# The seam between the expert tiles and the attention: logits, exponentials and one bias in another order

## What was changed

The first half of unit 0's logits is computed ahead of the last tile's products, and the first half of unit 1's right after them, ahead of unit 0's second half. The exponential of the first goes ahead of the last but one tile's relu on ScalarE, that of the second ahead of the last tile's relu. The numbering of the exponentials follows (logit_no). On VectorE the last tile's bias goes ahead of the laying out of batch 1's last maxima, and the register load of its expert ahead of the last maxima. The jobs of batch 3's keys and queries and of batch 1's last maxima change places in units 0 to 5, and probs lies in another place of the memory, since it is written while the last tile's weights are in use.

```diff
--- before.py
+++ after.py
@@ -153,9 +153,9 @@
         q_t1 = sb("q_t1", [P, G, N], F32R)
         k_t2 = sb("k_t2", [P, G, N], F32R)
         q_t2 = sb("q_t2", [P, G, N], F32R)
+        probs = sb("probs", [P, 2, HG, N], F32)
         k_t3 = sb("k_t3", [P, G, N], F32R)
         q_t3 = sb("q_t3", [P, G, N], F32R)
-        probs = sb("probs", [P, 2, HG, N], F32)
         o_t = sb("o_t", [P, N], F32R)
         acc = sb("acc", [P, NT, D], F32)
         lay = [lay_0, lay_1, lay_2]
@@ -234,7 +234,7 @@
 
         def unit_jobs(b, u):
 
-            plan = {(0, 0): [("max", 1, 1)], (0, 1): [("k", 3, 0)], (0, 2): [("k", 3, 1)], (0, 3): [("q", 3, 0)], (0, 4): [("q", 3, 1)],
+            plan = {(0, 0): [("k", 3, 0)], (0, 1): [("max", 1, 1)], (0, 2): [("k", 3, 1)], (0, 4): [("q", 3, 0)], (0, 5): [("q", 3, 1)],
                     (1, 0): [("max", 2, 0)], (2, 0): [("max", 2, 1)], (2, 5): [("max", 3, 0)], (3, 2): [("max", 3, 1)]}.get((b, u), [])
             last = {2: [("o", b - 1, 1)], 3: [("turn", b - 1, 0)], 4: [("out", b - 1, 0)], 5: [("out", b - 1, 1)],
                     6: [("out", b - 1, 2)], 7: [("out", b - 1, 3)]}.get(u, [])
@@ -319,6 +319,10 @@
         def wait_tail(eng, kind, part):
 
             eng.wait_ge(misc_filled, len(misc_no) + TAIL.index((kind, part)) + 1)
+
+        def logit_no(n, half):
+
+            return {(0, 0): 1, (1, 0): 2, (0, 1): 3}.get((n, half), 2 * n + half + 1)
 
         def logit_pair(half):
 
@@ -690,9 +694,23 @@
                     dst = o_t[:]
                 act.activation(dst, ring_bank(job), ACT.Copy).then_inc(freed_by_act, 1)
 
+            def exponentials(n, half):
+                act.wait_ge(logits_ready, logit_no(n, half))
+                if n == 0 and half == 0:
+
+                    act.wait_ge(y_made, FREE_1)
+                if half == 0 and n >= 2:
+
+                    act.wait_ge(pv_done, n - 1)
+                act.activation(probs[:, n % 2, 2 * half:2 * half + 2, :], logit_pair(half), ACT.Exp).then_inc(exp_done, 1)
+
             for n in range(NS + 1):
                 if n < NS:
                     rows_high(n)
+                if n == NS - 1:
+                    exponentials(0, 0)
+                if n == NS:
+                    exponentials(1, 0)
                 if n >= 1:
                     relu(n - 1)
                     for job in tile_jobs(n - 1):
@@ -709,12 +727,9 @@
                 for u in range(2 * HG):
                     n = 2 * HG * b + u
                     for half in range(2):
-                        act.wait_ge(logits_ready, 2 * n + half + 1)
-                        if half == 0 and n >= 2:
-
-                            act.wait_ge(pv_done, n - 1)
-                        act.activation(probs[:, n % 2, 2 * half:2 * half + 2, :], logit_pair(half), ACT.Exp).then_inc(exp_done, 1)
-                        if half == 0:
+                        if half == 1 or n >= 2:
+                            exponentials(n, half)
+                        if half == (n == 0):
                             for job in unit_jobs(b, u):
                                 if job[0] in KEPT:
                                     keep(*job)
@@ -938,7 +953,8 @@
                 if n < NS:
                     rows_low(n)
                 if n >= 1:
-                    e = dve.value_load(expert_i[0:1, n - 1:n], min_val=0, max_val=NE - 1)
+                    if n < NS:
+                        e = dve.value_load(expert_i[0:1, n - 1:n], min_val=0, max_val=NE - 1)
                     dve.wait_ge(y_made, n)
                     if n > 4:
 
@@ -947,10 +963,13 @@
                                       ALU.add).then_inc(y_biased, 1)
                     if NW + 2 + n < 2 * NE:
                         late_low(NW + 2 + n)
+                    if n == NS - 1:
+                        e = dve.value_load(expert_i[0:1, n:n + 1], min_val=0, max_val=NE - 1)
                     for item in tile_maxima(n - 1):
                         maximum(item)
-                        if item == group_scores[item[1], item[2] // HG][-1]:
+                        if item == group_scores[item[1], item[2] // HG][-1] and n < NS - 1:
                             lay_max(item[1], item[2] // HG)
+            lay_max(1, 1)
 
             def lay_o(b, g):
 
@@ -1118,7 +1137,7 @@
                 g, kt = divmod(u, QT)
                 n = 2 * HG * b + u
                 if n >= 1:
-                    pe.wait_ge(exp_done, 2 * n + half - 1)
+                    pe.wait_ge(exp_done, logit_no(n - 1, half))
                 elif half == 1:
                     pe.wait_ge(y_biased, NS)
                 if half == 0 and n >= 1:
@@ -1136,7 +1155,7 @@
 
                 g, kt = divmod(u, QT)
                 n = 2 * HG * b + u
-                pe.wait_ge(exp_done, 2 * (n + 1))
+                pe.wait_ge(exp_done, logit_no(n, 1))
                 if n == 0:
                     wait_kept(pe, [item for item in ring if in_bank[item] == RING][-1])
                 elif kt == 0:
@@ -1192,6 +1211,8 @@
                     turn_rows(n + 1)
                 pe.wait_ge(rows_hi, n + 1)
                 pe.wait_ge(rows_lo, n + 1)
+                if n == NS - 1:
+                    logits(0, 0, 0)
                 if n >= 2:
                     pe.wait_ge(y_biased, n - 1)
                 if n < NE:
@@ -1211,11 +1232,11 @@
                     fill(*job)
 
 
-            pe.wait_ge(rows_lo, NS)
             for b in range(B):
                 for u in range(2 * HG):
                     n = 2 * HG * b + u
-                    logits(b, u, 0)
+                    if n != 1:
+                        logits(*divmod(max(n, 1), 2 * HG), 0)
                     for item in half_scores[2 * n]:
                         scores(item)
                     for job in unit_jobs(b, u):
```

## The computation

```python
qk = (x @ Wqk_w.T + Wqk_b).reshape(b, n, H, E, 2)        # H = 8 heads of E = 8
q, k = qk[..., 0], qk[..., 1];  v = x @ Wv_w.T + Wv_b
attn = softmax(einsum('bhqd,bhkd->bhqk', q, k)) / HEAD_DIM ** 0.5
out = einsum('bhsl,bhlv->bhsv', attn, v) @ Wo_w.T + Wo_b

_, top_idx = top_k(x @ W_gate + b_gate, 2)                # 8 experts, 2 of them a token
y_all = relu(einsum('bsd,edh->bseh', x, W_e) + b_e)
y = take_along_axis(y_all, top_idx).mean(over the two)
```

## The kernel as it stood

| what | value |
|---|---|
| time, median of 3 runs | 312.27 us (311.08 to 313.07) |
| the profiled execution | 312.22 us, its span 310.0 us |
| TensorE matmul busy | 289.7 us (93%) |
| VectorE busy | 215.7 us (70%) |
| ScalarE busy | 166.9 us (54%) |
| GpSimd busy | 193.7 us (62%) |
| exponentials (L716) | 64, 1035 ns each |
| logits products (L1132) | 128, 500 ns each |
| copies out of the ring (L691) at the seam | 0.59 us each |
| share of the chain that ended last | PE 68%, POOL 8%, DVE 7%, ACT 5% |

### Profiler output for the unedited kernel

One profiled execution on the slowest core, in us unless ns is written; L12 is line 12 of the kernel. 1 busy time (PEld: TensorE's weight loads), 2 busy tenths in 40 slices (PEclk: granted clock), 3 DMA queues, 4 the chain that ended last, 5 costly groups with the idle time before them and its releaser, 6 DMA issues.

```text
span 310.0 us, 5491 instructions
## 1 busy us (share of the span) xinstructions
PE 289.7 (93%) x1711; PEld 193.6 (62%) x1711; DVE 215.7 (70%) x442; ACT 166.9 (54%) x250; POOL 193.7 (62%) x212
## 2 busy tenths in 40 slices
PE   7886999998999999999999999998899999999983
PEld 2475888886887777777777777785333333333322
DVE  3897876972874667876777787666468897885144
ACT  0668885721434222334332224442899978869950
POOL 4278792048998665699658865435648888885000
PEclk9999999959999999999999999999799999999998
DMA  7799999815254445444544455411799999999323
GB/s 222 244 395 368 308 309 392 340 34 170 97 175 134 140 147 160 136 131 142 172 136 135 138 171 151 122 70 68 260 276 265 141 209 209 145 231 176 83 82 135
DMA packets 29403, 57.50 MB, mean 185 GB/s; under 512 B 4928, under 2 KB 5056, under 8 KB 29248
## 3 DMA queue, kind: packets, MB, share of 16 engines
q1 hardware_dynamic: 19264, 37.49, 33.9%
q0 software_dynamic: 7728, 18.62, 29.0%
q10 hardware_dynamic: 2384, 1.04, 1.2%
HBM read 38.52 MB, written 18.61 MB: 184 GB/s over the span
## 4 chain that ended last, share of the span: by engine, by line
PE 68%; POOL 8%; DVE 7%; ACT 5%; issue 5%; DMA 3%; ACTq 2%; DVEq 0%; POOLq 0%
PE ps_l L1205 28%; PE ps_o L1145 7%; PE ps_l L1060 6%; PE ps_l L1132 6%; PE ps_l L1183 5%; POOL row_in L527 4%; DVE row_max L925 4%; ACT probs L716 3%; DMA xn_rows<-row_mid 3%; PE ps_r L1114 3%; PE ps_r L1153 3%; PE ps_r L1090 2%; POOL row_mid L543 2%; PE ps_l L1045 2%; PE ps_l L1170 1%
## 5 line engine op out<-in xcount | busy, mean ns | idle before, releaser
L1205 PE MATMUL ps_l<-w_split,t_hi 128*128 x312 | 100.1, 402 | 1.2 <-ACT t_hi L668 1.2
L925 DVE TENSOR_REDUCE row_max<-ps_r 128x1 f32<-128x512 f32 x112 | 73.1, 683 | 13.0 <-PE ps_r L1114 10.1
L673 ACT ACTIVATE row_mid<-row_mid 128x512 f32<-128x512 f32 x39 | 24.7, 632 | 93.9 <-DVE row_mid L946 91.9
L543 POOL TENSOR_TENSOR row_mid<-row_mid,bias_o 128x512 f32<-128x512 f32 x39 | 51.0, 1308 | 35.9 <-ACT row_mid L673 35.5
L716 ACT ACTIVATE probs<-ps_l 128x1024 f32<-128x1024 f32 x64 | 64.2, 1035 | 10.8 <-PE ps_l L1132 8.2
L1205 PEld LDWEIGHTS ps_l<-w_split,t_hi 128*128 128x128 f32 x312 | 55.8, 188 | 11.3 <-issue 1.5
L1205 PE MATMUL ps_l<-w_split,t_lo 128*128 x156 | 61.2, 393 | 0.0
L576 POOL DMA_INDIRECT acc<-expert_rows,slots_i x32 | 49.8, 1556 | 15.7 <-issue 8.8
L527 POOL DMA_INDIRECT row_in<-xn_rows,gather_i x39 | 40.7, 1044 | 23.8 <-DVE gather_i L890 17.4
L946 DVE TENSOR_TENSOR row_mid<-ps_l,bias_e 128x512 f32<-128x512 f32 x39 | 27.0, 692 | 33.9 <-PE ps_l L1205 32.2
L1132 PEld LDWEIGHTS ps_l<-q_t,k_t 32*128 32x128 f32 x128 | 11.8, 183 | 37.1 <-ACT probs L716 19.7
(11 more groups left out here) (175 smaller groups left out, 420.1 us busy)
## 6 DMA issues: line engine op xcount, KB each, us to landing
expert_rows<-row_mid SPq DMA_DIRECT2D x39, 256.0 KB, 2.0
w_split<-in_L_ffn_W_e_dram SPq DMA_DIRECT2D x8, 512.0 KB, 6.7
xn_rows<-row_mid SPq DMA_DIRECT2D x16, 256.0 KB, 6.6
w_split<-in_L_ffn_W_e_dram SPq DMA_DIRECT2D x4, 1024.0 KB, 9.3
acc<-in_L_attn_x_dram SPq DMA_DIRECT2D x16, 256.0 KB, 4.5
out_dram<-res SPq DMA_DIRECT2D x16, 256.0 KB
row_in<-in_L_attn_x_dram SPq DMA_DIRECT2D x8, 256.0 KB, 5.4
w_split<-in_L_attn_x_dram SPq DMA_DIRECT2D x8, 256.0 KB, 10.0
```

The costliest lines, as they stand in the source:

```text
L543: pool.tensor_tensor(row_mid[:, n % 4, :], row_mid[:, n % 4, :], bias_o[:], ALU.add).then_inc(y_done, 1)
L925: dve.tensor_reduce(row_max[:, b % 2, h, i:i + 1], ring_bank(item), AX.X, ALU.max).then_inc(freed_by_dve, 1)
L1205: mm = pe.matmul(ps_y[:, n % 2, :], a[:, n % 2, ks], rhs, start=(k == 0), stop=(k == 3 * KC - 1))
```

## On the chip

The edit saved 0.59% of the run time.

The changed kernel takes 309.96 us in the median of 20 runs (308.33 to 314.35), the kernel before 312.23 us in as many (310.49 to 316.11). The ratio is 0.9941, with a 95% interval from 0.9917 to 0.9964: 1.8 us less (1.1 to 2.6). Ratios and intervals are formed from the fast runs alone and are not the quotients of the medians over all runs, which lie 2.3 us apart here. A second comparison gave 309.67 against 312.94 us, ratio 0.9904 (0.9868 to 0.9941): 3.0 us less (1.8 to 4.1). The profiled execution took 309.99 us.

The account below looks back on a forecast made before the run. No engine was taken as full at the handover; later ScalarE sets the pace (9.32 of 10.00 us busy). Unit 2's 1.7 us lead was carried to the end: 312.3 - 1.7 = 310.6 us, range 309.2 to 312.3.

Parts of the forecast that it names:

- No work goes away; one exponential moves under the last tile's products.: At the handover from expert tiles to attention: the work stays, and one exponential (1.0 us) runs under the last tile's products.
- The last bias comes about 0.4 us earlier.: Last expert tile: its products end near 214.8 us, where the bias can start, some 0.4 us earlier than 215.35.
- The last exponential of unit 1 ends 1.0 us sooner.: ScalarE behind the last tile: relu, exponential, two copies and exponential end near 220.3 us, before near 221.3.
- Unit 2 starts 1.7 us sooner, as unit 0's values no longer queue behind unit 1's logits.: Unit 2's first exponential, needing unit 0's values: at 220.5 us instead of 222.33; 1.0 to 1.9 us earlier, say 1.7.
- The gain reaches the end.: Units after unit 2: each hangs on the one before, so the 1.7 us should last to the end.
- Were the clock's dip to shrink, up to another microsecond comes back.: Granted clock, 0.73 from 220 to 225 us: a smaller dip would return up to another microsecond, outside the sum.
- The way to the other side: units 1 to 5 wait for the copies, VectorE's maxima hold units 8 to 13.: Attention units: copies and later maxima delay 1 to 5, 8 to 13 stay put, longer clock dip: 313 us; no separate chance.

## Looking back

### Why the prediction was right

**The main cause.** The kernel is faster because unit 0's second exponential starts 1.1 us sooner behind the expert tiles: 5.14 us behind the start of the last but one tile's bias (the mark, from which times are counted here; those above 200 us are the profile's own), instead of 6.27. It stood behind the last bias, the relu, unit 0's first exponential and a copy; now the first exponential runs beneath the last tile's products and the copies come after. At full clock, unit 0's values, which need it, start 0.7 us sooner (7.11 against 7.78), unit 2 0.8 us sooner (8.63 against 9.45) and unit 7 1.1 us sooner (20.95 against 22.03); for the kernel before this is the trace in which six unread products kept the clock at full. Where the clock was down for 3.4 us, unit 7 came 1.3 us sooner (22.10 against 23.36). The last 0.3 us, between units 2 and 7, go with the other order of the copies: unit 3, now without one, takes 1.82 us instead of 2.72, unit 5, now with one, 2.28 instead of 1.81, and unit 2 2.72 instead of 2.56. It was not tested by itself, but at full clock the two kernels with the old order (with the unread products, with the last bias alone moved) need 12.58 and 12.57 us from unit 2 to unit 7, the two with the new one (the changed kernel, and the same with only the first exponential early) 12.32 and 12.38. From unit 7 to the end it is 75.0 or 75.1 us in all five traces whose clock is full from 298 to 306 us, two of before and three with changes, so the whole head start reaches the end.

Most of this can be had with the bias alone: moved ahead of the laying out in the kernel before, and nothing else, it brings unit 2 to 8.55 and unit 7 to 21.12. By its median that kernel gained less than the changed one beside it, though (311.43 and 309.67 us, for 312.94), and the traces' 0.2 us at unit 7 don't explain it.

**The second part is the clock.** Two traces of the kernel before both show TensorE's granted clock down right behind the seam (0.92 and 0.73, 0.78 and 0.54 in the two 5 us windows from 215 us); of two traces of the changed one, one does (0.81 and 0.85) and one does not. It costs 1.2 us in the changed kernel (unit 7 at 22.10 against 20.95) and 1.3 us in the one before, where the six unread products in TensorE's waits kept it full and alone lowered the median from 312.23 to 310.48 us. Over the whole run, a mean clock of 0.987 or more was had by 2 of the 60 runs of the kernel before that the later comparisons recorded, by 10 of 30 of the changed kernel and by 6 of 10 of that with the unread products. Runs of equal mean clock still differ: from 0.979 to 0.984 the median is 311.74 us in 17 runs of before and 309.91 us in 10 of the changed kernel. So, as an estimate, up to 1.8 us are the order's, where the traces show 1.1 to 1.3 us. The mean does not tell where the clock fell, and it falls in other places too, so how the 1.8 us by which the kernel is faster (3.0 us in a second comparison) divide between order and clock is argued, not shown.

The prediction was 310.6 us (309.2 to 312.3), within 1% at 0.83; measured 309.96 us. The way of the gain was right, but that the number came out so near is in part luck: the lead at unit 2 was taken too large, two gains were left out (between units 2 and 7, and how close ScalarE's instructions start), and the clock, which was no term of the sum, fell less often. Point by point:

- *No work goes away; one exponential moves under the last tile's products.* Right: busy times are equal to 0.3 us on every engine, and that exponential starts 0.3 us behind the mark.
- *The last bias comes about 0.4 us earlier.* It came 0.25 us earlier (3.37 for 3.63). Its new place is no part of the gain at the seam: in the changed kernel with the bias put back behind the laying out of the maxima, it still started at 3.37, and every exponential of units 0 and 1 at the same time. The bias's place and the early logits shorten the same wait, so they don't add: alone in the kernel before, the bias came at 2.72 and was worth 0.9 us.
- *The last exponential of unit 1 ends 1.0 us sooner.* Its start moved from 8.55 to 7.00, 1.55 us sooner: under-sized. The six instructions from unit 1's first exponential on were added up by their durations, near 4.9 us; in the trace they take 4.35 us (from 214.36 to 218.71), as the next instruction starts 0.90 us behind the start of an exponential of 1.02 us and 0.48 us behind that of a copy of 0.60 us.
- *Unit 2 starts 1.7 us sooner, as unit 0's values no longer queue behind unit 1's logits.* This step was wrong. They do queue: in the changed kernel unit 0's second exponential ends at 216.82, logits of unit 1 run from 216.87 and a score from 217.36, as soon as the copy of keys ahead of it is done, and the values start at 217.78. That is 1.98 us behind the exponential's start, where it was 1.68 before, and at full clock 1.97 against 1.52. Unit 2 came 1.1 us sooner in the traces with the lower clock (9.50 for 10.61) and 0.8 us at full clock (8.63 against 9.45), so 1.7 us was 0.6 to 0.9 us too large for this step, and 0.4 to 0.6 us for what the order gave at unit 7.
- *The gain reaches the end.* Right: where the clock is full in the tail, it is 75.0 us from unit 7 to the end before and 75.1 us after.
- *Were the clock's dip to shrink, up to another microsecond comes back.* Right in kind: one dip at the seam is worth 1.2 to 1.3 us in the traces. It stood outside the sum, and it may have made up for the term that was too large. The Trainium skill (TensorE: Matmul & The Clock Gate, Terms) puts the penalty of throttled time at that time x (1 - K/N), at half clock half of it; by that rule the 3.4 us at the seam would cost, as an estimate, 1.7 us. The traces show less, 1.2 to 1.3 us, and the measurement decides; that part of the slowed work lay beside ScalarE's is the likely reason, and not shown.
- *The way to the other side: units 1 to 5 wait for the copies, VectorE's maxima hold units 8 to 13.* It did not come: the moved copies widened the lead from 0.8 us at unit 2 to 1.1 us at unit 7, which the prediction had not counted.

### What to carry to other kernels

Where one stage hands over to the next, look for the one instruction that the next stage's second step waits for, and take out of its row what can run beneath the products of the old stage; but two moves that shorten the same wait count once, and a further job put ahead can delay that instruction again (with one early exponential instead of two it started at 4.66 instead of 5.14). Compare traces from a mark just ahead of the change and at the same granted clock: here three places where the clock may fall (between 60 and 80 us, at the seam, in the tail) moved the span by 1 us or more each, as much as the change itself. TensorE's short waits at a handover (0.6 and 1.07 us here) may cost time by way of the clock though another engine sets the pace, and a few unread products in them can give it back: 1.3 us at unit 7 here.

### What the runs showed of the hardware

- Two executions of one program differ in where the clock falls. In the 7 us from the mark on TensorE was busy for 6.28 us, at a clock of 1.00, in both traces of the changed kernel; in the 4 us behind them the clock was 0.57 in one and 1.00 in the other, TensorE busy throughout. So how busy TensorE was there does not tell the two apart. In all four traces in which it fell at the seam, it did so between 7 and 8 us behind the mark, after waits of TensorE of at most 1.07 us. The Trainium skill (TensorE: Matmul & The Clock Gate, What's actually happening) says that activity releases the throttle; the kernel before with six unread products in those waits, at 1.00 behind the seam, agrees, by one trace and a lower median.
- A fall in the tail, from 298 to 306 us, took 1.2 us in each of three traces (76.2 or 76.3 us from unit 7 to the end, for 75.0 or 75.1); all three had the full clock at the seam.
- A VectorE instruction on 128x16 elements took 0.85 us before (from 213.64 us, GpSimd's addition running from 213.16 to 214.46) and 0.17 us after; with the bias put back in the changed kernel, another of 0.19 us took 1.17 us, from 213.81 to 214.98, while GpSimd's addition ran from 213.61 to 214.92. Each slow one overlaps a GpSimd addition and ends with it. The Trainium skill (SBUF — State Buffer, SBUF: two separate sides) has a port pair that the two engines share as an exclusive lock, in VectorE's two-port modes or where VectorE has two inputs in SBUF and GpSimd reads SBUF; the one that comes later is blocked until the other's instruction is done. The second row has two inputs, and both agree in their ends; whether the first, with one input, ran in such a mode no trace here shows. The 0.68 us of the first are a part of why the last bias was late before: it starts behind this laying out, and with the bias ahead of it the bias came 0.9 us sooner.
